# Column tables sent between units, the first loads in another order, and GpSimd for the last spreads

### Which function is being tuned?

```python
ret = jnp.einsum('BGMTS,GMN->BGNTS', x, wI)          # wI = w + identity
hq = jnp.einsum('BGMTS,BTGIM->BGITS', x, qw1)        # rank 2, by row
ret = ret + jnp.einsum('BGITS,BTGIM->BGMTS', hq, qw2)
hk = jnp.einsum('BGMTS,BSGIM->BGITS', x, kw1)        # rank 2, by column
ret = ret + jnp.einsum('BGITS,BSGIM->BGMTS', hk, kw2)
ret = ret + x * qdd[..., None]                       # diagonal, by row
ret = ret + x * kdd[..., None, :]                    # diagonal, by column
```

### What was edited?

A column table for ring_own is asked for in the fourth round of a step, for the step after the next; before, it was the second round. One for ring_swap is asked for in the second round, for the next step; before, it was the fourth, for the step after the next. Both go to TensorE's queue after the second unit of the round and no longer at its end. ScalarE spreads for ring_swap in the second round of a step, not in the first. The rows of the q table that VectorE makes are those of steps 0 and 1, not of 0 and 3, and the first loads are reordered. From step 5 of the third tile on, GpSimd spreads the rows of q1, with a single instruction per step.

```diff
-TABLE_ROUND = {"own": 1, "swap": 3}
-SHARES = {0: ((0, 1, 2, 3),)}
+TABLE_ROUND = {"own": (3, 2), "swap": (1, 1)}
+TABLE_UNIT = 1
+SHARES = {1: ((0, 1, 2, 3),)}
+POOL_FROM = (2, 5)
...
     def spreader(stream, at):
+        tile, ph, s = streams[stream][at]
+        if ph == "q1" and (tile, s) >= POOL_FROM:
+            return "pool"
         return "act" if stream == "swap" and at else "dve"
...
-    by_vector = (0, 3)
+    by_vector = (0, 1)
...
-            of_e = mask if streams[stream][at][1][0] == "q" else same_e[:, :]
+            of_e = mask if streams[stream][at][1][0] == "q" and spreader(stream, at) == "dve" else same_e[:, :]
...
             load_x(0, 0)
             load_x(0, 1)
+            load_factors(sp, "dve", 1)
+            load_x(0, 2)
             load_factors(sp, "pool", 0)
-            load_x(0, 2)
+            load_x(0, 3)
+            load_factors(sp, "dve", 2)
+            load_x(0, 4)
             load_factors(sp, "pool", 1)
-            load_x(0, 3)
-            load_factors(sp, "dve", 1)
-            load_x(0, 4)
+            load_x(0, 5)
+            load_factors(sp, "dve", 3)
+            load_x(0, 6)
             load_factors(sp, "pool", 2)
-            load_x(0, 5)
-            load_factors(sp, "dve", 2)
-            load_x(0, 6)
+            load_x(0, 7)
+            load_factors(sp, "dve", 4)
+            load_x(0, 8)
             load_factors(sp, "pool", 3)
-            load_x(0, 7)
-            load_x(0, 8)
+            load_x(0, 9)
+            load_x(0, 10)
             load_factors(sp, "pool", 4)
-            load_x(0, 9)
-            load_factors(sp, "dve", 3)
-            load_x(0, 10)
+            load_x(0, 11)
+            load_x(0, 12)
             load_factors(sp, "pool", 5)
-            load_x(0, 11)
-            load_factors(sp, "dve", 4)
-            load_x(0, 12)
-            load_factors(sp, "pool", 6)
             load_x(0, 13)
             load_x(0, 14)
             load_x(0, 15)
-            load_factors(sp, "pool", 7)
+            load_factors(sp, "pool", 6)
...
             for i in range(len(items["pool"])):
                 make(pool, "pool", i)
+            for at in range(len(streams["swap"])):
+                if spreader("swap", at) == "pool":
+                    ready_to_spread(pool, "swap", at)
+                    pool.tensor_tensor(*spread_all("swap", at)).then_inc(filled["swap"]["pool"], 1)
...
-                    if n % STEP_GROUPS == TABLE_ROUND[stream]:
-                        at = streams[stream].index((tile, ph, n // STEP_GROUPS)) + 2
+                    on, ahead = TABLE_ROUND[stream]
+                    if n % STEP_GROUPS == on:
+                        at = streams[stream].index((tile, ph, n // STEP_GROUPS)) + ahead
...
-                send_tables(next_tables(some))
+                    if j == TABLE_UNIT:
+                        send_tables(next_tables(some))
```

More of the change, by code:

```diff
@@ L439, in _ @@
                         if tile == 0:
-                            load_factors(sp, "pool", 8 + n)
+                            load_factors(sp, "pool", 7 + n)
                         if tile == 1:
@@ L446, in _ @@
                     if tile == 0:
-                        for i in range(8 + free, own_items + 3):
+                        for i in range(7 + free, own_items + 3):
                             load_factors(sp, "pool", i)
```

### What did one profiled run look like?

One profiled execution on the slowest core, in us unless ns is written; L12 is line 12 of the kernel. 1 busy time (PEld: TensorE's weight loads), 2 busy tenths in 40 slices (PEclk: granted clock), 3 DMA queues, 4 the chain that ended last, 5 costly groups with the idle time before them and its releaser, 6 DMA issues.

```text
span 403.8 us, 18733 instructions; the slowest of 8 cores (396.7 to 403.8 us)
## 1 busy us (share of the span) xinstructions
PE 333.9 (83%) x8504; PEld 316.0 (78%) x8504; DVE 258.6 (64%) x349; ACT 238.9 (59%) x510; POOL 104.6 (26%) x133
## 2 busy tenths in 40 slices
PE   8895997779886888887857788898866879999994
PEld 8894997669776788777757687888765779989993
DVE  4364478773756688783646478785654678975663
ACT  1252567775655658776455467777663667986430
POOL 0667488740000075777100003810000000000000
PEclk9898899998999999999999989999998999999999
DMA  5999948660699875566699966634698972003998
GB/s 142 295 280 293 295 132 204 170 162 3 156 291 292 263 199 173 169 192 212 159 283 256 298 157 169 211 115 143 173 285 246 274 190 60 5 3 71 251 263 256
DMA packets 77806, 78.65 MB, mean 195 GB/s; under 512 B 8096, under 2 KB 73632, under 8 KB 77728
## 3 DMA queue, kind: packets, MB, share of 16 engines
q1 hardware_dynamic: 77728, 77.46, 68.3%
HBM read 43.89 MB, written 33.55 MB: 192 GB/s over the span
## 4 chain that ended last, share of the span: by engine, by line
PE 64%; issue 14%; DVE 8%; ACT 5%; DMA 4%; SPq 3%; POOL 1%; POOLq 0%
PE prod L622 58%; DVE ring_own L480 5%; ACT ring_swap L527 4%; PE prod L574 4%; DMA outer<-q_factors 3%; DMA pool_factors<-q_factors 2%; DVE outer L511 2%; PE own_table L574 2%; SPq L381 2%; ACT inner L540 1%; DVE inner L511 1%; SPq L348 0%; SPq L398 0%; SPq L357 0%; POOL pool_factors L320 0%
## 5 line engine op out<-in xcount | busy, mean ns | idle before, releaser
L622 PE MATMUL prod<-outer,ring_own 64*64 64x128 f32 x4096 | 275.0, 282 | 24.0 <-issue 18.9
L622 PE MATMUL prod<-inner,ring_swap 64*64 64x128 f32 x4096 | 270.5, 279 | 24.3 <-issue 13.8
L622 PEld LDWEIGHTS prod<-outer,ring_own 64*64 64x64 f32 x4096 | 258.5, 186 | 28.9 <-issue 23.2
L622 PEld LDWEIGHTS prod<-inner,ring_swap 64*64 64x64 f32 x4096 | 255.4, 185 | 32.3 <-issue 27.7
L511 DVE TENSOR_TENSOR outer<-prod,outer 128x512 f32<-128x512 f32 x128 | 88.2, 691 | 79.9 <-PE prod L622 78.9
L540 ACT ACTIVATE inner<-prod 128x512 f32<-128x512 f32 x128 | 75.1, 605 | 95.5 <-PE prod L622 95.5
L511 DVE TENSOR_TENSOR inner<-prod,inner 128x512 f32<-128x512 f32 x128 | 85.6, 687 | 32.7 <-PE prod L622 31.8
L540 ACT ACTIVATE outer<-prod 128x512 f32<-128x512 f32 x128 | 71.4, 595 | 42.3 <-PE prod L622 42.3
L527 ACT ACTIVATE ring_swap<-prod,same_e 128x256 f32<-128x256 f32 x128 | 50.0, 481 | 14.4 <-PE prod L574 14.4
L320 POOL TENSOR_TENSOR pool_factors<-pool_factors 128x512 f32<-128x512 f32 x31 | 33.5, 1079 | 94.7 <-DMA pool_factors<-q_factors 90.0
L527 ACT ACTIVATE ring_swap<-q_table,same_e 128x256 f32<-128x256 f32 x124 | 52.7, 500 | 0.0
(11 more groups left out here) (24 smaller groups left out, 27.0 us busy)
## 6 DMA issues: line engine op xcount, KB each, us to landing
outer<-x_tiles SPq DMA_DIRECT2D x64, 512.0 KB, 6.7
out_tiles<-outer SPq DMA_DIRECT2D x128, 256.0 KB, 4.6
pool_factors<-q_factors SPq DMA_DIRECT2D x28, 280.0 KB, 5.8
outer<-q_factors SPq DMA_DIRECT2D x4, 280.0 KB, 10.5
pool_factors<-k_factors SPq DMA_DIRECT2D x6, 140.0 KB, 5.5
outer<-k_factors SPq DMA_DIRECT2D x2, 140.0 KB, 4.2
base_sb<-base SPq DMA_DIRECT2D x2, 8.0 KB, 2.7
```

The source lines that it names most:

```text
L622: last = pe.matmul(prod[there * HALF:(there + 1) * HALF, bank(*group), j, :], ring[stream][rows, at % RINGS, :, :, one - first_matrix(tile ...
```

### How long did it take before?

| what | value |
|---|---|
| median of 3 runs | 403.77 us (402.63 to 405.53) |
| profiled execution, its own time | 405.71 us |
| span of its slowest core | 403.8 us (cores: 396.7 to 403.8) |
| PE busy | 333.9 us, 83% |
| VectorE (DVE) busy | 258.6 us, 64% |
| ScalarE (ACT) busy | 238.9 us, 59% |
| GpSimd (POOL) busy | 104.6 us, 26% |
| mean DMA rate | 195 GB/s |
| share of PE in the chain that ended last | 64%, and issue 14% |

### What was expected?

TensorE was taken to bound most of the kernel, pausing for a spread, a table or data. The terms summed as 403.8 - 5 - 6 + 5 - 1 = 396.8 us; predicted 397 us, between 388 and 405.

### Did it help?

The edit saved 1.3% of the run time.

The changed kernel takes 399.82 us (398.27 to 400.73, 4 runs), the kernel before beside it 403.55 us. The medians lie 3.7 us apart; the ratio of the two kernels is 0.9868, with a 95% interval of 0.9824 to 0.9912, which would be 5 us or 1.3%. In a later set of runs it had 399.32 us against 403.11, a ratio of 0.9899 (0.9841 to 0.9956). So the change is worth 4 to 5 us, about 1%. The runs lie well inside the range of 388 to 405 us and near the forecast of 397 us. The single parts, though, are worth far more and far less than the forecast had it.

The account below looks back on a forecast made before the run.

Parts of the forecast that it names:

- First stage: Start of the kernel: factor load issued earlier, VectorE's wait and the low-clock stretch after it vanish, 5 us gained.
- Column stages: Column steps: tables sent between units, never right behind their spread, take away about 0.25 us in 24 steps, 6 us.
- Later spread on ScalarE: Column steps: stall unchanged; row steps: spread after the second round adds about 0.25 us wait in 21 steps, 5 us lost.
- 0.7 us of stall per step stays: Column stages: ScalarE's spread, one round later, delays the next drain just as much, about 0.7 us a step.
- GpSimd's spreads: Last 11 row steps: GpSimd spreads 1024 elements in about 2.2 us, within a step, relieving ScalarE, 1 us gained.
- The rival of 413 us: All 45 ScalarE-spread steps: 0.5 us TensorE stall each, 22 us against 12 gained, about 413 us; slower had chance 0.15.

### Why was the prediction right in its total and wrong in its parts?

The main cause of the measured gain is the round in which TensorE asks for a column table of ring_own, the buffer of the first layer's matrices (a step has four rounds). A table needs the bank that VectorE's spread reads, so asked for in the second round of a step it stood in TensorE's queue behind a spread that VectorE had only just begun. Asked for two rounds later, it finds the spread done. That edit alone took the kernel from 403.11 to 394.11 us, a ratio to the kernel before of 0.977, and TensorE's mean wait behind this spread from 13.3 to 4.1 us. The new loads add to it: together the two reach 389.55 us, a ratio of 0.962. Two other parts of the change, tables between units and the later spread on ScalarE, then give more than half of that back: the whole change had 399.32 us on the same chip.

- **First stage: 5 us forecast, and 5 us shorter (40.1 to 35.1 us).** The factors that VectorE waited 6.05 us for are there in time, the stretch at half the clock behind that pause is gone, and an x chunk sets the end instead, as was foreseen. What the forecast missed is that the loads alone, on the kernel before, bring only 0.7% (ratio 0.993): half of the 5 us is lost 30 us later, where TensorE waits 2.1 us for the second tile's column piece, which GpSimd finishes at 81.1 us and no longer at 77.7. With the later own table, which asks for that piece two rounds later, this wait is 0.5 us in the mean, and the loads bring 1.5% (from 0.977 to 0.962). The widths of the intervals leave it open whether 1.5% is more than 0.7%; the wait is what shows the difference.
- **Column stages: 6 us forecast, for tables "between units, and never right behind the spread".** This step failed: it booked two edits as one gain, and their effects have opposite signs. Never right behind the spread is worth 9 us by itself, 2.9 of them in the first stage, where the forecast had booked them to the loads. The column stages are shorter by 1.6 to 1.8 us each, near the 6 us forecast for all three, and the row stages by 1.0 to 1.5, except the last with 0.4; these lengths, each from one profiled execution, add up to more than the 9 us timed. Loads and later table together were forecast at 11 us and brought 13.6. Between units costs: with the tables put back to the end of the round the changed kernel had a ratio of 0.974 instead of 0.987. The round's products end later by the tables', so ScalarE's drain, the spread and the next drain all come later, and TensorE's mean wait for these drains is 13.5 us instead of 8.1. That this is the way of the loss rests on those waits. In the changed kernel the tables of both streams go in one round. Where only one goes, in the kernel with only the new loads and the later own table, the place gave 0.970 against 0.962, with intervals that meet.
- **Later spread on ScalarE: no cost forecast in the column stages, 5 us in the row stages.** With the spread and its table put back by one round the changed kernel had a ratio of 0.974 instead of 0.987, some 5 us; the same edit also sends the two streams' tables in different rounds, and no run parts the two. That "0.7 us of stall per step stays" was wrong on both counts. Before, TensorE waited for these drains only 11 times on the slowest core, 6.8 us in all and 0.7 at the longest; and in the mean the wait went from 5.9 to 13.5 us, nearly all of it in the column stages, and is 3.9 with the early spread. In the row stages the size came near the forecast: on one chip, row stages 2 and 3 were 40.6 and 41.7 us in the changed kernel and 38.2 and 40.0 in the kernel with only the new loads and the later own table, 4.1 us in 16 steps or 0.26 us a step, against 0.25 forecast; row stage 1 showed none of it. The way of it is not the forecast one. In row stages 1 to 3 TensorE waits for ScalarE 1.0 us in the changed kernel and 0.5 in the other; in row stage 2 it is pauses without a releaser that grow, from 4.8 to 7.4 us (means of 8 cores). Why is open, so that the size fits is luck as far as the runs show. The Trainium skill's page "Perfetto Trace Analysis" (the section on the tensor engine's instruction) says that ScalarE, VectorE and GpSimd are strict FIFOs. The trace agrees: in the kernel with tables at the round's end a spread ran from 188.05 to 189.62 us, and the drain behind it began only at 189.49.
- **GpSimd's spreads: 1 us forecast.** Taken away from the changed kernel they cost it about 3 us (a ratio of 0.996 against 0.987 and 0.990, the last with an interval that meets it); added to the kernel with the early spread they changed nothing that the noise lets one see (0.964 against 0.962). It looks as if they mend a harm that the later spread does. That GpSimd is given only row tables, with the lane factors from SBUF, fits what the Trainium skill's page "Trainium Kernel Development and Optimization" says in its key constraints: GpSimd can't reach PSUM, where the column tables and VectorE's copy of the factors lie. No run here tried it.
- **The rival of 413 us** needed half a microsecond of stall in 45 steps, 22 us (the page after has 52 such steps; the last tile's columns were left out). The later spread costs about 5 us, a quarter of it.

So the forecast of 397 us came near 399.8 by luck, since its errors cancelled in part. What gains was taken too small (11 us against 13.6), and what gives back far too small (4 us against 9.8), since a part that costs was booked as a gain.

### What carries over to other kernels?

When a table passes through one shared buffer, ask for the next as late as its reader allows: a wait in an in-order queue stops everything behind it, and two rounds later was worth 2.3% here. Try extra work for an engine behind the instruction that releases others, not ahead of it: that was worth 1.2% where two tables went at once, and nothing sure where one did. Time each part of a combined change alone and with the others: this one of 0.987 held a pair of edits worth 0.962.

### What did the runs show that was not expected?

TensorE pauses that the profile ascribes to nothing ("issue") sum to 28 to 33 us in every one of these kernels, mean of 8 cores, whatever was changed. They are rare where DMA is idle. Three stretches of the kernel with the new loads and the later own table, the end of a column stage, the turn to the last row stage, and that stage: busy time of each engine (PE, PEld, DVE, ACT, POOL), granted clock, DMA share, GB/s.

```profile
288.00:304.00 16.00, 11.55 (x309) 10.77 (x310) 8.06 (x12) 8.25 (x18) 0.00 (x0) 1.00 1.00 302
...
306.00:320.00 14.00, 11.38 (x333) 10.59 (x337) 10.22 (x15) 8.65 (x20) 0.00 (x0) 1.00 0.80 217
320.00:336.00 16.00, 15.84 (x528) 15.46 (x525) 14.72 (x22) 15.13 (x35) 0.00 (x0) 1.00 0.03 7
```

TensorE's waits in the first and in the second of them:

```profile
PE prod L621 <- issue: 4.5, 3, 2.7
```

```profile
PE prod L621 <- DVE inner L510: 1.3, 1, 1.3
PE prod L621 <- DVE outer L510: 1.3, 2, 0.9
```

With DMA busy all the time TensorE is busy 72% (11.55 of 16 us) and 4.5 us are such pauses; with next to none, 99% (15.84 of 16 us) and 0.2, at the same full clock, 2.4 GHz. But DMA alone does not make them: in the stretch between, with DMA at 0.80, TensorE is busy 81% and all its idle time is waits for VectorE's drains. What the link is was not tried. These pauses are the largest sum of waits left.
